# Graph network on one core: the engine that copies the sum table's slices in the last node stage

**Trace summary.** The page is one execution under the profiler, slowest core; times in us unless marked ns, Lnnn a source line. Parts: engine busy times, 40 slices in busy tenths (PEclk is TensorE's granted clock), DMA queues, the critical chain, the costliest instruction groups (busy, mean ns, idle before and its releaser), DMA issues.

```text
span 4452.2 us, 68648 instructions
## 1 busy us (share of the span) xinstructions
PE 1822.7 (41%) x9371; PEld 1530.2 (34%) x9371; DVE 2434.7 (55%) x9895; ACT 412.1 (9%) x1028; POOL 3238.6 (73%) x3461
## 2 busy tenths in 40 slices
PE   7401211211111000000087667666666666666578
PEld 7400100100100000000044656555556656565567
DVE  2306666566566566566566445445444444445458
ACT  2100100100100000000034000000000000000015
POOL 6677777777777777777664777777777777777764
PEclk6555655655655555555577787888877787888889
DMA  9803343343343322322465443444444443444448
GB/s 348 342 25 115 101 132 87 109 123 93 107 118 97 99 81 81 90 81 81 132 202 169 127 127 110 127 127 127 127 127 127 127 126 110 127 127 127 130 146 279
DMA packets 347414, 582.94 MB, mean 131 GB/s; under 512 B 103488, under 2 KB 251303, under 8 KB 329313
## 3 DMA queue, kind: packets, MB, share of 16 engines
q0 software_dynamic: 130800, 257.78, 22.1%
q1 hardware_dynamic: 159759, 182.56, 13.2%
q10 hardware_dynamic: 56418, 138.83, 8.3%
HBM read 412.11 MB, written 166.73 MB: 130 GB/s over the span
## 4 chain that ended last, share of the span: by engine, by line
POOL 58%; issue 22%; PE 8%; DMA 8%; DVE 2%; ACT 1%; POOLq 0%; DVEq 0%; SPq 0%; ACTq 0%
POOL sb_big L660 32%; POOL sb_lower L660 24%; DMA sb_lower<-x,sb_idx_tiles 4%; PE ps_V L965 3%; POOL z_at_start L686 2%; PE ps_V L806 1%; DMA z_at_start<-sb_big 1%; DMA sb_lower<-in_x_dram 1%; DMA sb_lower<-x 1%; DVE sb_big L1688 1%; PE ps_V L923 1%; DMA sb_lower<-rows,sb_nidx 0%; DMA out_dram<-sb_lower 0%; PE ps_V L922 0%; PE ps_T L796 0%
## 5 line engine op out<-in xcount | busy, mean ns | idle before, releaser
L660 POOL DMA_INDIRECT sb_big<-zu_rows,sb_idx x1531 | 1445.2, 944 | 469.6 <-issue 466.7
L660 POOL DMA_INDIRECT sb_lower<-x,sb_idx_tiles x1505 | 1422.9, 945 | 490.1 <-issue 444.4
L965 PE MATMUL ps_V<-sb_lower 128*128 128x128 f32 x6252 | 1011.4, 330 | 650.1 <-DMA sb_lower<-x,sb_idx_tiles 513.7
L965 PEld LDWEIGHTS ps_V<-sb_lower 128*128 128x128 f32 x6252 | 959.2, 241 | 714.4 <-DMA sb_lower<-x,sb_idx_tiles 558.7
L1688 DVE TENSOR_TENSOR sb_big<-ps_V,sb_big 128x256 f32 x1563 | 663.4, 424 | 843.5 <-PE ps_V L965 678.2
L855 PE MATMUL ps_T<-sb_ident,sb_lower 128*128 128x128 f32 x392 | 97.0, 338 | 1056.7 <-ACT sb_tileT L1046 559.3
L1467 DVE TENSOR_TENSOR sb_big<-ps_V,sb_big 128x2176 f32<-128x2176 f32 x46 | 111.5, 2425 | 592.9 <-DMA sb_big<-zu_rows,sb_idx 592.9
L855 PEld LDWEIGHTS ps_T<-sb_ident,sb_lower 128*128 128x128 f32 x392 | 63.2, 177 | 1079.5 <-ACT sb_tileT L1046 564.9
L1508 DVE TENSOR_TENSOR_SCAN sb_big<-ps_E,sb_big 128x34 f32<-128x34 f32 x2944 | 355.4, 209 | 1.6
L1458 DVE TENSOR_TENSOR_SCAN ps_V<-ps_V,sb_big 128x34 f32<-128x34 f32 x2944 | 354.6, 220 | 0.0
L896 PE MATMUL ps_T<-sb_ident,sb_scratch 128*64 128x128 f32 x4 | 1.1, 421 | 772.3 <-DVE sb_scratch L1539 772.3
(11 more groups left out here) (272 smaller groups left out, 2082.2 us busy)
## 6 DMA issues: line engine op xcount, KB each, us to landing
sb_lower<-x ACTq DMA_DIRECT2D x3712, 1.0 KB
sb_lower<-x SPq DMA_DIRECT2D x3712, 1.0 KB
rows<-sb_big ACTq DMA_DIRECT2D x46, 1224.0 KB
z_at_start<-sb_big ACTq DMA_DIRECT2D x46, 1088.0 KB, 8.7
sb_big<-z_at_start SPq DMA_DIRECT2D x46, 1088.0 KB
sb_zx<-zu_rows SPq DMA_DIRECT2D x2816, 0.2 KB
sb_lower<-in_x_dram SPq DMA_DIRECT2D x36, 768.0 KB, 6.4
own<-sb_lower SPq DMA_DIRECT2D x28, 896.0 KB, 5.6
```

The lines of the kernel that those rows point to most:

```text
L660: pool.indirect_dma_start(to, None, table, bass.IndirectOffsetOnAxis(ap=index.bitcast(U32), axis=0), **more).then_inc(done, 16)
L965: mm = pe.matmul(tile_sums[m % 2][j][:, h, :], rows[:, h * P:(h + 1) * P], tile_hot[m % 2][:, j, :], start=True, stop=True)
```

**Old kernel.**

| what | value |
|---|---|
| median of 3 runs | 4459.49 us (4450.39 to 4466.43) |
| time of the profiled execution, and its span | 4454.07 us, 4452.2 us |
| last node stage: first slice copy to the end | 4301.17 to 4452.2 us |
| PE / DVE / ACT / POOL busy in 4300 to 4340 us | 38.04 / 25.36 / 15.48 / 25.07 us |
| the same in 4340 to 4380 us | 40.00 / 37.49 / 24.28 / 22.75 us |
| the same in 4380 to 4420 us | 39.38 / 37.10 / 24.39 / 25.74 us |
| DMA in these three stretches | 204, 290 and 327 GB/s |
| PE's granted clock in them | 0.92, 1.00, 1.00 |
| slice copies of POOL (L755), 98 in all | 387 to 932 ns each, 398 in the middle |
| `spread` on POOL (L758) | 14, 2553 ns each |
| first PE wait for a slice copy | 4.9 us |

**Task.**

```python
def _mean_aggregate(x, edge_index, num_nodes):
    src, dst = (edge_index[0], edge_index[1])
    msgs = x[src]
    summed = jax.ops.segment_sum(msgs, dst, num_segments=num_nodes)
    counts = jax.ops.segment_sum(jnp.ones((edge_index.shape[1],), x.dtype), dst, num_segments=num_nodes)
    return summed / jnp.maximum(counts, 1.0)[:, None]
h = x
agg = _mean_aggregate(x, edge_index, x.shape[0])
out = agg @ W_l.T + b_l
out = out + x @ W_r.T
out = jax.nn.relu(out)
return out + h
...
x = _layernorm(x + _L1_gnn_ref(x, edge_index, edge_weight, W_l, b_l, W_r), axis=-1)
```

**Modification.** The slice copies go from GpSimd's program to ScalarE's. The ranks of the first group are loaded ahead of the wait for the table, and the first group's slices are copied at once. From then on the ranks of group g+1 are loaded at the begin of group g, and the slices of pair q of group g+1 are copied right behind ScalarE's evacuation of pair q of group g. GpSimd keeps making `spread` and no longer waits for the table. PE's waits are the same as before.

```diff
--- before.py
+++ after.py
@@ -744,15 +744,7 @@
             gather_tiles(NI, 0, TT)
 
 
-            pool.wait_ge(acc_step, NT)
             for g in range(NG):
-                at_rank = [pool.alloc_register(f"rank{g}_{k}") for k in range(GB + 1)]
-                pool.load(at_rank, rank_of_i[0:1, g, :])
-                at_rank = [pool.snap(r, donate=True, min_val=0, max_val=N) for r in at_rank]
-                for q in range(NQ):
-                    wait(pool, n_turned[1], NQ * (g - 1) + q + 1)
-                    for j, b in enumerate(PAIRS[q]):
-                        pool.tensor_copy(windows[q][:, j, :, :], acc[:, :, bass.ds(at_rank[b], P)]).then_inc(windows_made, 1)
                 pool.wait_ge(places_loaded[g % 2], 16 * (g // 2 + 1))
                 wait(pool, n_made[1], NQ * (g - 1))
                 pool.tensor_scalar(spread[g % 2][:, :, :], places[g % 2][:, :, :], node[:, 0:1], None, ALU.is_equal
@@ -1243,7 +1235,22 @@
                 act.dma_start(out[(g * GB + GB - 1) * P:(g * GB + GB - 1) * P + rows, :], yg1[g % NX][0:rows, GB - 1, :]
                               ).then_inc(n_stored[1][g % NX], 16)
 
+            def ranks_of(g):
+                regs = [act.alloc_register(f"rank{g}_{k}") for k in range(GB + 1)]
+                act.load(regs, rank_of_i[0:1, g, :])
+                return [act.snap(r, donate=True, min_val=0, max_val=N) for r in regs]
+
+            def windows_of(q, at_rank):
+                for j, b in enumerate(PAIRS[q]):
+                    act.copy(windows[q][:, j, :, :], acc[:, :, bass.ds(at_rank[b], P)]).then_inc(windows_made, 1)
+
+            at_rank = ranks_of(0)
+            act.wait_ge(acc_step, NT)
+            for q in range(NQ):
+                windows_of(q, at_rank)
             for g in range(NG):
+                if g + 1 < NG:
+                    at_rank = ranks_of(g + 1)
                 if g >= 2:
                     std(1, g - 2, g % 2)
                 for q in range(NQ):
```

**After the run.** The edit hardly moved the run time (+0.21%).

| kernel | median | runs | ratio to before, 95% interval |
|---|---|---|---|
| before | 4448.28 us (4439.96 to 4468.11) | 22 | |
| changed | 4457.65 us (4451.97 to 4479.42) | 22 | 1.0021 [1.0011, 1.0031] |

The change costs 9.4 us, 0.21%. The profiled executions lie farther apart (spans 4452.2 and 4477.6 us), but most of that arose before the change acts: the first slice copy starts at 4301.17 us in the one and at 4316.88 us in the other. What the change acts on is the stage from that copy to the end: 151.0 us before, 160.7 us after, and the 9.7 us between them agree with the timed difference.

What follows compares the result with a forecast made beforehand. PE was taken to set the last stage's pace at first, 9.06 us a group, with a store-and-load loop through memory behind it. That loop's +6 us less about 1 us at the start gave +5 us, 4464 us, range 4453 to 4479 us.

Steps and rivals of the forecast that it cites:

- Forecast +5 us and no clear change: Whole kernel: +5 us to 4464 us, with a chance of 0.69 of staying within 0.3%.
- A copy costs about 0.3 us where copies overlap: Last node stage, ScalarE: 0.4 us a copy, about 0.3 us where they overlap, 2.1 to 2.8 us a group.
- Up to 1 us for loading eight registers: Last node stage, ScalarE: the register load adds up to 1 us a group to the copies.
- ScalarE has gaps of about 3 us for them, so PE keeps its 9.06 us: Last node stage: ScalarE's gaps, about 3 us a group, take the copies; PE keeps nearly 9.06 us a group.
- the 1.06 us ahead of the square root: Last node stage: a ScalarE gap counted, with 1.14 us ahead of a pair's evacuation, as room for copies.
- The strongest rival: Last node stage: unusable gaps make ScalarE need 10.6 us a group against 9.06; 4478 us; slower by over 0.3%: 0.25.
- That rival's +18 us: Last node stage: twelve groups at 10.6 us against 9.06 bring +18 us, 4478 us; slower by over 0.3%: 0.25.
- The loop through memory: Last node stage: normalization ends some 2 us later, delaying its store and the load four groups on; 3 x 2 = +6 us.
- About 1 us back at the start: Start of the last node stage: loading the first registers ahead of the wait for the table saves about 1 us.
- Faster by much is closed: Last node stage: PE needs 127 of 131 us, so at most 4 us to gain; faster by over 0.3%: 0.06.

**Why the forecast was nearly right in its number and wrong in its reason.**

The main cause: ScalarE became the engine that sets the pace of the last stage. Seven slice copies (2.1 us) and one load of eight registers (1.6 to 1.8 us in the middle groups) a group were added to a queue that waited for other engines for only 2.2 to 2.7 us a group before, and a group went from 9.17 us (four groups in the middle, square root to square root) to 10.39 us. The kernel takes 9.4 us more (ratio 1.0021 [1.0011, 1.0031]), the stage 9.7 us. With the loads alone taken out the stage fell from 160.7 to 153.1 us, with 78 of the 98 copies alone taken out to 150.3 us (151.0 before the change), and with the load doubled it rose to 170.5 us.

- **Forecast +5 us and no clear change, measured +9.4 us.** The direction held, and 0.21% is within the 0.3% that was called likeliest. The sum was too small by half. That 4464 us lies so near to the measured 4457.65 us is luck: it was counted from a median of three runs, 4459.49 us, which was 11.2 us above the 4448.28 us of 22 runs, and that hid the 4.4 us that the sum lacked.
- **A copy costs about 0.3 us where copies overlap.** Right: two of them and the step to the next instruction take 0.61 us, and a lone one lasts 0.41 us. By the Trainium skill, "ScalarE: Activation LUTs", section "What ACT_TABLE_LOAD costs", an ACTIVATE with immediate operands takes 186 ns + 0.833 ns an element, 93 ns more for each pointer operand, and neighbours overlap by about 93 ns. The trace agrees, for the copies too: an estimate of 399 ns by that rule for 256 elements against 407 ns measured, an estimate of 306 ns apart against 0.305 us, and for the normalization with two pointers an estimate of 585 ns against 598 ns.
- **"Up to 1 us for loading eight registers."** This is the step that failed. The load took 0.55 us in the first groups, where no store had been issued ahead of it. Of the ten behind stores five in a row, from 4348 us on, took 1.58 to 1.82 us, one took 2.86 us, and four took 0.54 to 0.73 us. The kernel before had a sign of it: of the same 14 loads on GpSimd, 0.57 us in the median, three took 1.38, 2.04 and 2.22 us. By the Trainium skill, "DMA: Bandwidth & Descriptors", section "Latency and other measured facts", such a load costs about 600 ns at least; the trace has its floor at 0.54 us, and its durations in six of these ten were three to five times that. By estimate, had the nine loads between the second and the eleventh square root taken 0.55 us each instead of 12.0 us together, the queue would have needed 7.1 us less, and these groups would have lost nothing against the kernel before.
- **"ScalarE has gaps of about 3 us for them, so PE keeps its 9.06 us"** (the time of a group when nothing holds PE up). The waits for PE were read rightly, but the 1.06 us ahead of the square root wasn't a gap, so only 2.2 to 2.7 us were open. Half of the sum was left undone as well: 2.1 us of copies and the full 1 us of load already exceed 3 us, and the measured 2.1 + 1.8 = 3.9 us exceed them by far. Two rows of the kernel before show what filled the 1.06 us, the issue of the two stores:

```profile
4377.01 0.39 ACTq L1242 DMA_DIRECT2D out_dram<-sb_lower  x1
4377.43 0.56 ACTq L1243 DMA_DIRECT2D out_dram<-sb_lower  x1
```

- **The strongest rival: the gaps can't be used, and a group takes 6.8 + 2.8 + 1.0 = 10.6 us.** It came within 0.2 us of the measured 10.4 us, by two errors that cancel (copies 0.7 us too dear, load 0.8 us too cheap).
- **That rival's +18 us** was too much because it compared every group with 9.06 us. In the kernel before the later groups already took longer: second to twelfth square root 93.8 us, 9.38 us a group, because there the chain that ended last ran through stores and loads (8.43, 9.34, 5.01 and 12.35 us in turn, with DMA at 327 GB/s). The changed kernel took 99.5 us for the same ten, so 5.7 us come from there. 2.4 us arise before the second square root and 1.6 us behind the twelfth; 5.7 + 2.4 + 1.6 = 9.7 us.
- **The loop through memory: copies ahead of the normalization delay its store and the load into the same buffer, three turns of 2 us.** Not what happened. With the copies still ahead of the normalizations but the register loads gone the stage lay 2.1 us above the kernel before, not 6. In the changed kernel the chain runs along ScalarE's own queue through the middle groups. The delayed normalization acts more directly: VectorE's first step of a group waits for it, and began 0.09 us behind its end.
- **About 1 us back at the start, since the first ranks are loaded ahead of the wait.** Right: from the table's last addition to the first copy it took 1.00 us before, 0.11 us after.
- **Faster by much is closed.** Right, for the reason given: PE had 4 us to give in 131.

What stays open: why the register load is long. It isn't only its place behind the issue of the stores, because with the load moved behind the first evacuation it still took 1.59 us in the median. It isn't the rate of the transfers alone either: in the changed kernel DMA moved 343 to 358 GB/s during the five long loads in a row and 347 to 411 GB/s during the four short ones. Whether moving the load wins part of the time back isn't settled (stage 159.8 us, but a median only 3.6 us over the one before).

**What to carry to other kernels.**

An engine's busy share isn't the fill of its queue: register loads, DMA issues and the gaps that they leave count as idle, so add up the engine's queue for one period, from one instruction to its next occurrence, and compare that with the period, before giving the engine more. When work moves with a register load, price the load on the engine that has it now, at its median and its worst. And when a rival sum overshoots, check it against the real period of every part of the stage: what another limit had already slowed can't be lost twice.

**What the hardware showed that I had not expected.**

- One load of eight registers from SBUF took 0.54 to 0.57 us at its shortest, on ScalarE and GpSimd alike. Among the stores and loads of the later groups it took either 0.54 to 0.8 us or 1.4 to 2.9 us: six of ten were long in the changed kernel, eight of ten in a second profile of it, and three of 14 on GpSimd.
- The issue of a store can be long in the same way: the second store's issue, 0.56 us as a rule, took 1.96 us once in the kernel before, at 4424.07 us.
- Of two such loads in a row behind two DMA issues the first took 1.76 us and the second 0.86 us, in the medians.
